# Projection and attention joined in one stage, the last pair of projection tiles beside the first eight rows of scores

### What does this kernel compute?

```python
# x: (4, 1024, 1024); H, HKV, DH, GROUP = 16, 4, 64, 4
q = (x @ Wq).reshape(b, t, H, DH)
k = (x @ Wk).reshape(b, t, HKV, DH)
v = (x @ Wv).reshape(b, t, HKV, DH)
q, k = _apply_rope(q, sin, cos, half), _apply_rope(k, sin, cos, half)
att = jnp.einsum('bthgd,bshd->bhgts', q.reshape(b, t, HKV, GROUP, DH), k) / np.sqrt(DH)
att = softmax(where(causal, att, -inf))
y = jnp.einsum('bhgts,bshd->bthgd', att, v).reshape(b, t, d)
x = _layernorm(x + y @ Wo)
# then cross-attention with ctx_1024, and an 8-bit feed-forward layer
```

### Which lines change?

Both functions now add their instructions to one block, so no meeting of the engines stands between them. The projection's own loops end one pair early; `project_qkv` hands back the functions for what is left (`ProjectionEnd`), and `attention` calls them inside its lists: the eight steps of pair 47 one by one behind the scores of rows 0 to 7, the evacuations, splits, rotation and stores of pairs 46 and 47 at set places between the attention's operations. Waits on single semaphores guard the PSUM banks and the SBUF that both stages use, so the buffers of the attention are allocated in another order, and three small ones now belong to `Staging`. The bodies of `project`, `evacuate`, `rotate`, `split_high`, `split_low` and `store` are the old ones, moved outward. The diff's core:

```diff
-        def drain(engine, kind, step):
-            for n in range(NB):
-                for pair in range(PAIRS):
-                    step(n, pair)
-            step(NB, 0)
-
-        block = ctx.enter_context(nc.Block())
+        def all_but_last(step):
+            for q in range(PQ - 1):
+                step(q // PAIRS, q % PAIRS)
...
-            drain(act, "scalar", step)
+            all_but_last(step)
...
-            for q in range(PQ):
+            for q in range(PQ - 1):
                 if q % PAIRS != VALUES:
-                    rotate(q)
-
-        return [(hi_stored, PQ * 32), (lo_stored, PQ * 32)]
+                    rotate(pool, q)
+
+        return ProjectionEnd(PQ, PAIRS, functools.partial(project, n=NB - 1, pair=PAIRS - 1), evacuate, rotate, split_high, split_low,
+                             store, projected, evacuated, lo_ready, [(hi_stored, PQ * 32), (lo_stored, PQ * 32)])
...
-def attention(nc, K, staging, finished, stores, semaphores, qT_in, kT_in, v_in, wo, yT):
+def attention(nc, block, K, staging, finished, projection, semaphores, qT_in, kT_in, v_in, wo, yT):
...
+        BESIDE = projection.number - 1
...
         @block.sync
         def _(sp):
-            for stored, number in stores:
-                sp.wait_ge(stored, number)
...
-            load_k(1)
+            sp.wait_ge(projection.projected, BESIDE)
             load_v(0)
             load_v(1)
+            for part in range(2):
+                projection.store(sp, BESIDE - 1, part)
...
                     if v < GROUPS * UNITS:
                         load_q(v)
+                    if n + 1 == 2 * GROUP:
+                        sp.wait_ge(projection.projected, BESIDE + 1)
+                        load_k(1)
+                        for part in range(2):
+                            projection.store(sp, BESIDE, part)
+                        for stored_parts, number in projection.stores:
+                            sp.wait_ge(stored_parts, number)
...
+                if n == 1:
+                    pe.wait_ge(projection.lo_ready, projection.number - projection.pairs + 1)
                 after(pe, exp_done, n - S_RING + 1)
...
+                if k < T_RING:
+                    pe.wait_ge(projection.evacuated, BESIDE + k // 2)
                 after(pe, pT_lo_ready, k - T_RING + 1)
...
                 if j == 0:
+                    if v == 0:
+                        pe.wait_ge(projection.evacuated, BESIDE + 1)
                     after(pe, y_copied, v)
...
                 if kind == "S":
                     scores(n)
+                    if n < KD:
+                        projection.project(pe, k=n)
...
                 if kind == "E":
                     exponential(n)
+                    if n in (1, 9):
+                        projection.split_high(act, BESIDE - 1 + n // 9)
...
+            projection.evacuate(dve, BESIDE - 1)
             for kind, n in plan.steps("DVE"):
                 if kind == "M":
+                    if n == 9:
+                        projection.evacuate(dve, BESIDE)
                     maximum(n)
+                    if n in (2, 10):
+                        projection.split_low(dve, BESIDE - 1 + n // 10)
...
                 if kind == "N":
                     scale(n)
-                    if n == UNITS * GROUP:
+                    if n + 1 == 2 * GROUP:
+                        projection.rotate(pool, BESIDE)
+                    if n == 2 * ROWS:
                         pool.sem_clear(finished.numbers())
...
-            stores = project_qkv(nc, K, staging, projecting, x.rearrange(rows), w_qkv, rope_cos, rope_sin, qT, kT, v)
-            stores = attention(nc, K, staging, projecting, stores, attending, qT, kT, v, wo, yT)
+            with nc.Block() as block:
+                projection = project_qkv(nc, block, K, staging, projecting, x.rearrange(rows), w_qkv, rope_cos, rope_sin, qT, kT, v)
+                stores = attention(nc, block, K, staging, projecting, projection, attending, qT, kT, v, wo, yT)
```

More of the change, by code:

```diff
@@ L1 @@
+import collections
+import functools
 import math
@@ L113, in __init__ @@
         self.bias = ctx.enter_context(nc.sbuf_tensor("xbias", [P, 2], F32))
+        self.neg_max = ctx.enter_context(nc.sbuf_tensor("neg_max", [P, GROUP * NT], F32))
+        self.row_sum = ctx.enter_context(nc.sbuf_tensor("row_sum", [P, GROUP * NT], F32))
+        self.factor = ctx.enter_context(nc.sbuf_tensor("factor", [P, GROUP * NT], F32))
         self.k_loaded = [sem(f"k_loaded{i}") for i in range(2)]
@@ L173, in _, with project_qkv @@
             nc.vector.tensor_copy(K.ident_h[:], K.ident[:])
-def project_qkv(nc, K, staging, semaphores, x, w_qkv, rope_cos, rope_sin, qT_out, kT_out, v_out):
+ProjectionEnd = collections.namedtuple("ProjectionEnd", "number pairs project evacuate rotate split_high split_low store "
+                                       "projected evacuated lo_ready stores")
+def project_qkv(nc, block, K, staging, semaphores, x, w_qkv, rope_cos, rope_sin, qT_out, kT_out, v_out):
     with ExitStack() as ctx:
@@ L249, in chunks_of_pair, with store @@
             return [chunk for k in range(KD) for chunk in chunks_during(n, pair, k)]
-        def drain(engine, kind, step):
-            for n in range(NB):
-                for pair in range(PAIRS):
-                    step(n, pair)
-            step(NB, 0)
-        block = ctx.enter_context(nc.Block())
+        def all_but_last(step):
+            for q in range(PQ - 1):
+                step(q // PAIRS, q % PAIRS)
+        def store(sp, q, s):
+            ready, stored = ((hi_ready, hi_stored), (lo_ready, lo_stored))[s]
+            n, pair = q // PAIRS, q % PAIRS
+            b, i = n // 2, n % 2
+            cols = slice(i * BANK, (i + 1) * BANK)
+            if pair == VALUES:
+                if s == 0:
+                    return
+                sp.wait_ge(lo_ready, q + 1)
+                for c in range(2):
+                    for g in range(2):
+                        row = (b * HKV + 2 * c + g) * T + i * BANK
+                        sp.dma_start(v_out[row:row + BANK, :].rearrange("(t p) c -> p t c", p=P),
+                                     values[:, c, g::2, :, :].bitcast(F32).rearrange("p t s d -> p t (s d)"))\
+                            .then_inc((hi_stored, lo_stored)[g], 16)
+                return
+            sp.wait_ge(ready, q + 1)
+            heads, first = (kT_out, b * HKV) if pair == KEYS else (qT_out, b * H + (pair - QUERIES) * GROUP)
+            for e in range(2):
+                dst = heads.rearrange("(x s e f) t -> s e f x t", s=2, e=2, f=HALF)[s, e, :, first:first + GROUP, cols]
+                sp.dma_start(dst, split[:, e, s, :].bitcast(F32)).then_inc(stored, 16)
         @block.sync
@@ L273, in load_w @@
                     .then_inc(w_loaded[2 * (pair % 2) + half], 16)
[L275 to L295, removed]
             load_x(0, 0)
@@ L315, in _ @@
                         load_x(n + 1, 1)
-                    if q > 0:
-                        store(q - 1, 0)
-                        store(q - 1, 1)
+                    if 0 < q < PQ - 1:
+                        store(sp, q - 1, 0)
+                        store(sp, q - 1, 1)
                     if n == NB - 2 and pair == PAIRS - 1:
@@ L325, in _, with project @@
                             staging.load_q(sp, qT_out, 0, AttentionPlan.TILES[v], v)
-            store(PQ - 1, 0)
-            store(PQ - 1, 1)
+        def project(pe, n, pair, k):
+            q = n * PAIRS + pair
+            if k == 0:
+                after(pe, evacuated, q - 1)
+            if pair == 0:
+                pe.wait_ge(xT_lo_ready, n * KD + k + 1)
+            if n == 0 and k % LATE == 0:
+                pe.wait_ge(w_lo_ready, 2 * pair + k // LATE + 1)
+            for s, (w, xs) in enumerate(((w_hi, xT_hi), (w_lo, xT_hi), (w_hi, xT_lo))):
+                for c in range(2):
+                    last = nc.tensor.matmul(ps_w[q % 2][:, c * BANK:(c + 1) * BANK], w[:, pair, k, c, :], xs[:, slot(n, k), :],
+                                            start=(k == 0 and s == 0), stop=(k == KD - 1 and s == 2))
+            if k == KD - 1:
+                last.then_inc(projected, 1)
+            elif pair == PAIRS - 1:
+                last.then_inc(xT_used, 1)
         @block.tensor
@@ L349, in transpose_values, with step @@
                 last.then_inc(v_transposed, 1)
[L351 to L366, removed]
             for k in range(4):
                 transpose_x(0, k)
[L370 to L379, removed]
+            def step(n, pair):
+                for k in range(KD):
+                    project(pe, n, pair, k)
+                    if n == 0 and pair == 0 and k < 4:
+                        transpose_x(0, k + 4)
+                    if pair == 1 and k == 1:
+                        transpose_values(n)
+                    for chunk in chunks_during(n, pair, k):
+                        transpose_x(*chunk)
+            all_but_last(step)
```

(72 more changed lines are left out.)

### What did one profiled run look like?

One profiled execution on the slowest core, in us unless ns is written; L12 is line 12 of the kernel. 1 busy time (PEld: TensorE's weight loads), 2 busy tenths in 40 slices (PEclk: granted clock), 3 DMA queues, 4 the chain that ended last, 5 costly groups with the idle time before them and its releaser, 6 DMA issues. The chain is left out here.

```text
span 2510.5 us, 35293 instructions
## 1 busy us (share of the span) xinstructions
PE 2402.3 (96%) x13050; PEld 1922.6 (77%) x13065; DVE 1621.5 (65%) x2673; ACT 1188.9 (47%) x2287; POOL 883.4 (35%) x930
## 2 busy tenths in 40 slices
PE   7999999997999999999999799999899999999797
PEld 6888888886788888888788678888678787878443
DVE  4433333336989889888989676444356656565797
ACT  3111111115999999999999621100142323231398
POOL 0121221113666666666666321111011101010397
PEclk9999999998999999999999999999889998999899
DMA  6333333343444444444443454443302212212365
GB/s 221 131 118 127 125 129 113 108 121 105 118 115 116 106 107 123 108 115 108 116 118 89 149 180 175 151 151 126 109 30 80 89 72 72 88 59 76 118 241 202
DMA packets 236298, 301.67 MB, mean 120 GB/s; under 512 B 15456, under 2 KB 156768, under 8 KB 236128
## 3 DMA queue, kind: packets, MB, share of 16 engines
q1 hardware_dynamic: 236128, 299.43, 37.8%
HBM read 165.15 MB, written 117.44 MB: 113 GB/s over the span
## 5 line engine op out<-in xcount | busy, mean ns | idle before, releaser
L809 POOL TENSOR_SCALAR prob<-prob,factor 128x640 f32<-128x640 f32 (+7 forms) x512 | 376.3, 747 | 288.9 <-DVE factor L788 288.6
L782 DVE TENSOR_REDUCE neg_max<-ps_s 128x1 f32<-128x640 f32 (+7 forms) x512 | 386.3, 755 | 92.3 <-PE ps_s L715 86.1
L756 ACT ACTIVATE prob<-ps_s,neg_max 128x640 f32<-128x640 f32 (+7 forms) x512 | 382.3, 748 | 53.3 <-DVE neg_max L782 47.2
L712 PE MATMUL ps_s<-kT,qT 128*128 128x512 f32 (+2 forms) x1536 | 384.0, 361 | 14.0 <-PEq L181 9.6
L792 DVE TENSOR_TENSOR pT_lo<-ps_t,pT_hi 128x512 fp32r<-128x512 f32 x576 | 382.4, 680 | 4.3 <-ACT pT_hi L763 3.4
L763 ACT ACTIVATE pT_hi<-ps_t 128x512 fp32r<-128x512 f32 x576 | 337.1, 601 | 14.6 <-PE ps_t L724 10.9
L712 PEld LDWEIGHTS ps_s<-kT,qT 128*128 128x128 f32 x1536 | 270.2, 190 | 74.2 <-issue 20.6
L724 PE MATMUL ps_t<-ident_r,prob_words 128*128 128x128 f32 x2304 | 270.8, 248 | 1.1 <-DVE pT_lo L792 0.2
L737 PE MATMUL ps_o<-pT_hi,v_sb 128*128 128x512 f32 x576 | 259.4, 450 | 1.2 <-ACT y_both L768 0.9
L724 PEld LDWEIGHTS ps_t<-ident_r,prob_words 128*128 128x128 f32 x2304 | 231.0, 141 | 21.0 <-issue 2.5
L361 PE MATMUL ps_w<-xT_hi,w_qkv_hi 128*128 128x512 f32 x768 | 242.9, 398 | 0.9 <-DVE w_qkv_lo L449 0.9
(11 more groups left out here) (167 smaller groups left out, 4019.7 us busy)
## 6 DMA issues: line engine op xcount, KB each, us to landing
qT_all<-split SPq DMA_DIRECT2D x128, 256.0 KB, 2.5
qT<-qT_all SPq DMA_DIRECT2D x128, 256.0 KB, 3.2
x_in<-x SPq DMA_DIRECT2D x64, 512.0 KB, 3.4
x_in<-in_x SPq DMA_DIRECT2D x64, 256.0 KB, 3.9
kT<-kT_all SPq DMA_DIRECT2D x32, 512.0 KB, 6.9
y_low<-y_both SPq DMA_DIRECT2D x128, 128.0 KB, 2.2
yT<-y_sb SPq DMA_DIRECT2D x128, 128.0 KB, 2.9
x_res<-in_x SPq DMA_DIRECT2D x32, 512.0 KB, 3.4
```

Of the source, the lines that this page charges most:

```text
L712: nc.tensor.matmul(out[:, first:first + wide], qT[:, v % Q_RING, h, :], kT[group % 2][:, part, first:first + wide], start=(part == 0), sto ...
L756: nc.scalar.activation(probabilities(prob, n), ps_s[n % S_RING][:, 0:width(n)].rearrange("p (j k) -> p j k", k=P), ACT.Exp, bias=neg_max[: ...
L782: nc.vector.tensor_reduce(neg_max[:, n % ROWS:n % ROWS + 1], ps_s[n % S_RING][:, 0:width(n)], axis=AX.X, op=ALU.max, negate=True).then_inc ...
L809: nc.gpsimd.tensor_scalar(row, row, factor[:, n % ROWS:n % ROWS + 1], 1.0, ALU.mult, ALU.mult).then_inc(p_normed, 1)
```

### How long did it take before?

| | us |
|---|---|
| median of 3 runs (2510.35 to 2512.78) | 2511.21 |
| profiled execution, its own time | 2512.32 |
| its span in the profile | 2510.5 |
| busy in the span: PE / DVE / ACT / POOL | 2402.3 / 1621.5 / 1188.9 / 883.4 |
| busy from 660 to 700: PE / DVE / ACT / POOL | 39.95 / 35.24 / 36.27 / 24.31 |
| a wide row of scores (1024 keys) at full clock, first matmul to mask's end (585.14 to 586.41) | 1.27 |
| a narrow row (128 keys), the same (589.06 to 589.60) | 0.54 |
| maximum of a row of 1024 / 896 / 128 | 1.23 / 1.09 / 0.29 |

### Did it help?

The kernel needs nearly the same time, 0.25% less.

The changed kernel took 2505.97 us (median of 12 runs, 2503.6 to 2507.22) against 2512.81 (12 runs of before, 2509.3 to 2513.92): a ratio of 0.9975, 95% interval 0.9967 to 0.9983. That is 6.8 us less by the medians. The profiled execution took 2506.3 us, its span is 2504.2.

A forecast was written before the change was run, and what follows sets the result against it. No engine is full around the change: a drain and refill lie between projection matmuls and TensorE-bound attention. The third low split comes 9.6 us earlier, the clock takes back 1.3, leaving 8.3: 2503.0 us, range 2496.5 to 2509.5.

The forecast's parts named there:

- 9.60 us in which TensorE stood between projection and attention: Between the projection's last matmuls and the attention's first score: TensorE stands still 9.60 us; the change removes this meeting.
- The in-order wait: ScalarE's high split waits for GpSimd's rotation; if this starved TensorE, some 18 us lost against 10 gained, 2519 us; slower 0.07.
- the block of rows and steps: Eight score rows between the last pair's eight steps: 10.9 us projection plus 7.2 us rows, about 18.1, ending near 578.0.
- the chain behind it: After the block, from row 8's score to the third low split: 13.4 us, ending near 591.4 instead of 601.0.
- some 3 us of starving: During the chain behind the block, TensorE starves for some 3 us.
- a clock that falls: After TensorE starves, a clock that falls again takes back about 1.3 us of the gain.
- 8.3 us reach the attention's end: In the attention behind the third low split TensorE hardly idles, so the remaining gain of 8.3 us should reach the end.
- 9.6 were gained at the third low split: Third low split of transposed probabilities done near 591.4 instead of 601.0, 9.6 us earlier.

### Why was the prediction right, and where its account was loose?

**The main cause.** The prediction was 2503.0 us, 8.2 us faster, within 2496.5 to 2509.5; the median was 2505.97, 6.8 us faster than before (ratio 0.9975, 0.9967 to 0.9983). Of the 3.0 us between forecast and median, 1.6 is that before took 2512.81 in 12 runs and not the 2511.21 of its first three. The gain comes from the eight rows of scores lying beside the last pair: they fill the attention's pipeline while TensorE still has projection matmuls to do. With the stages joined but the last pair ahead of the rows, the kernel took 2513.78 us against 2513.91 (1.0001, 0.9992 to 1.001), and the changed one 2505.64 on the same chip: the rows beside the pair are worth 8.1 us. By themselves the eight rows took 12.4 us, of which TensorE waited 4.9 for exponentials; beside the pair's steps it stood still for under 0.1 us in 17.3.

**Joining alone pays only as far as the tail is out of the way.** The prediction began from the 9.60 us in which TensorE stood between projection and attention. They are gone, and at row 8 of the scores the changed kernel is 17.2 us ahead of before (counted from VectorE's first operation on the last pair but one); 10.1 of this is there with the pair ahead of the rows too, the other 7.1 come with the rows beside it. But in those 9.60 us the other engines finished the last pair: evacuation, rotation, high and low split ended at 578.33, 2.1 us before the first score. Joined, that tail stands inside the attention's fixed lists: of the 17.2 us 10.9 are left at the third low split of transposed probabilities, a loss of 6.3 us, and the same 6.3 us are lost with the pair ahead of the rows (10.1 to 3.8). Moving the rotation earlier gives back 2.9 of these 6.3 in both kernels; that the rest is the tail too was only argued. By the attention's end a further 1.8 (2.6 in a second trace) are gone, and 3.0 with the pair ahead. So there the standstill's gain was paid back almost whole. With the pair ahead and the rotation moved ahead of the scaling of rows 6 and 7, 6.0 us reached the attention's end, and the kernel took 2508.1 us against 2512.74 (0.9982, 0.9973 to 0.9991).

**The in-order wait was foreseen, and its sum was right.** The prediction named it: GpSimd rotates behind the scaling of row 7, which waits for a factor that VectorE makes after the tenth maximum and two low splits, and ScalarE and VectorE wait in order. It put the block of rows and steps at 18.1 us and the chain behind it at 13.4; the trace has 17.3 (559.4 to 576.7) and 13.1 (576.7 to 589.8). One link it left out: the third low split stands on VectorE behind the low split of the last pair (1.22 us), so the chain's end took 1.9 us behind the pair's high split and not 1.3, while the links ahead were a little shorter than forecast. ScalarE's wait in the chain is 3.54 us. With the rotation moved ahead of rows 6 and 7 the wait was 0.59, the attention ended 3.2 to 4.0 us earlier and the kernel took 2501.87 us, against 2505.64 for the changed one on the same chip. With 2.5 us of other GpSimd work ahead of the rotation the wait was 5.98 us and the attention ended 1.6 to 2.4 us later. The rotation itself is two operations of GpSimd on 128x512, 1.28 us each; VectorE's product of that size, which reads one operand from PSUM, takes 0.68. The Trainium skill, GPSIMD Engine Reference, says in its opening lines that VectorE is about twice as fast at ordinary elementwise arithmetic; the trace agrees, 1.9 times.

**Starving and the clock: too small, and not all clock.** The prediction gave TensorE some 3 us of starving and 1.3 us for a clock that falls. The trace has two waits, 2.03 and 2.54 us, 4.6 in all, and the granted clock is 0.66 from 590 to 595, when TensorE is busy throughout, and back at 1.00 from 595. The Trainium skill, TensorE: Matmul & The Clock Gate, Part 1, says that the clock is throttled by default and that activity releases it; here the clock does fall after the waits and returns after a busy stretch. From the third low split to the attention's end the changed kernel has 819.4 us where before has 817.6: 1.8 us (2.6 in the second trace), against the 1.3 allowed. In that stretch the granted clock is 0.50 for 3.5 us (6.3 in the second trace) and never in before, so the clock plausibly makes part of it. It does not make all: with the rotation earlier the clock is 1.00 throughout the stretch, and it still takes 819.1 us, 1.5 more than before. What makes that stays open.

**The term that missed.** The prediction let 8.3 us reach the attention's end and then the end of the kernel, with nothing lost in the stages behind. That 8.3 stood at the attention's end is in part luck: 10.9 us and not 9.6 were gained at the third low split, and 1.8 (2.6) and not 1.3 were lost behind it, so that 9.1 were left (8.3 in the second trace). At the end of the spans, counted from the same operation, it was 5.9 (4.5). The traces of before belong to runs 0.5 and 1.3 us under their medians, and by the medians of all runs the gain was 6.8 us and, compared a second time, 8.3 (2513.91 to 2505.64): what is lost behind the attention lies between nothing and some 4 us. The traces show where most of it arises: in the output projection, which follows at once. From the attention's last matmul to that stage's last, before took 373.8 and 373.9 us, the changed kernel 375.7 and 376.6; from there to the end, 718.7 and 719.4 against 720.0 and 719.7. The granted clock 16 to 18 us into it was 1.00 and 0.93 in before, and 0.50 in both traces of the changed kernel. With the rotation earlier or later, which leaves the rest of the change in place, it was 1.00 again and the stage took 374.0 and 373.3 us. Those two traces are of the fastest runs of their kernels (2500.32 and 2505.57 us), so they show that the change need not cost this, but not how often it does; what decides when the clock comes back there stays open.

### What carries over to other kernels?

Time in which the critical engine stands at a stage boundary holds the tail of the old stage and the filling of the new one; joining the stages gains only as far as the tail no longer blocks, and the filling lies beside other work of the critical engine. When the tail is put into the next stage's fixed lists, find for each of its operations the instruction ahead of it that is ready last: here moving one rotation ahead of two small scalings was worth another 3.8 us (2505.64 to 2501.87).

### What did the runs show of the hardware?

The removal of a wait can give more than its own length. With the stages joined and the last pair ahead of the rows TensorE waited 3.06 us for one low split and then ran at half clock from 595 to 600 while busy all the time (26 matmuls); with 3 us taken from ScalarE's wait the clock stayed at 1.00 there (33 matmuls), and the attention ended 5.2 us earlier. That the clock makes the 2.3 us beyond the 2.9 at the third low split is argued and not shown.

The same kernel does not get the same clock each time. In two traces of the changed kernel row 8 and the third low split come at the same times (18.0 and 29.5 us), but behind that split the granted clock is 0.50 for 3.5 us in one and for 6.3 in the other, and the attention ends 0.8 us later in the second.
